# Cross-attention and quantised FFN: w_q ahead of x, all products of M ahead of the x transposes, VectorE's statistics in another order

## Chip, cores and metric

The kernel runs on one core of a Trainium2 chip. The metric is the device time of one execution in microseconds (us), as the median of several runs. Engines are named as in the profile: PE is TensorE (PEld its weight loads), DVE is VectorE, ACT is ScalarE, POOL is GpSimd, SP is SyncE.

## The reference

Two batches of 1024 tokens of width 256 go through a gated cross-attention with 77 context tokens, then through a feed-forward layer whose activations and weights are rounded to 8-bit codes.

```python
def xattn(x, context, ln_gamma, ln_beta, w_q, w_kv, w_out, b_out, gate):   # 16 heads of 64
    xn = layernorm(x) * ln_gamma + ln_beta
    q = (xn @ w_q).reshape(B, SQ, 16, 64)
    k, v = split(context @ w_kv)
    attn = softmax(einsum('bqhd,bkhd->bhqk', q * SCALE, k))
    out = einsum('bhqk,bkhd->bqhd', attn, v).reshape(B, SQ, 1024) @ w_out + b_out
    return out * tanh(gate)

x = x + tanh(g_xattn) * xattn(layernorm(x), ctx, ...)
x = x + tanh(g_ffn) * ffn(layernorm(x), ...)     # fake-quantised x, weights and hidden values
```

## The kernel before

The tokens are cut into 16 tiles of 128. Because there are only 77 keys, the kernel folds the weights into the keys once: **M** = w_q times K (per head), so that a tile's scores are one product of normalised x with M. In the same way **VW** = V times w_out. Both are kept as a high and a low fp16 half. All of this is the preparation, about the first 55 us; then a loop over the 16 tiles does scores, softmax and the weighted sum of VW; then comes the FFN.

The order of the work on each engine is written out by hand, one program per engine, and engines wait for each other by semaphores. Every engine works strictly in its own order, so an instruction that waits holds up all that stands behind it on that engine.

The preparation is a numbered list of jobs on PE, each of which fills one of the eight PSUM banks (`bank_of`), and each of which must be read before the bank is used again (`claim`):

- J_CTX: the context transposed; J_K (3 jobs): K for all heads, out of w_k; J_COL: gamma, beta and b_out as columns.
- J_WQ (4 jobs): w_q transposed. ACT copies each out of its bank.
- J_M (12 jobs, in pairs): the products of M (`scores_products`). ACT reads each bank as the high half, DVE then subtracts it as the low half (line 1014); only DVE's reading frees the bank.
- J_X0 to J_X3: x of four tiles each, normalised and transposed. `statistics(g)` on DVE takes mean and variance of group g (lines 903 to 909), `roots(g)` on ACT the square root, `deviations(a, z)` on DVE the negative mean and 1/root with one Newton step (lines 914 and 894 to 898, six instructions on at most 128x8 numbers), `normalised(g)` on POOL applies them (line 599), PE transposes (line 1277), `affine(g)` on ACT applies gamma and beta, and `low(g)` on POOL splits the result into halves (lines 567 and 569, two instructions each for two halves of the width).
- J_V (3 jobs): V out of w_v, copied by ACT; J_VT (12 jobs): the products of VW, read by ACT (`values`) and by DVE (`value_low_halves`, line 1003).

`front(i, ...)` on DVE takes the maxima of a tile's scores and subtracts them (lines 928 and 935), `softmax_sums` the sums of the exponentials and their reciprocals (lines 947 and 951); `normalise` and `low_half` on POOL (lines 581 and 589) finish the probabilities. `awake(n, bank)` on PE issues n matmuls of 512 columns whose result nobody reads (fillers).

Of the kernel before, what the change touches and what calls it, by code (L numbers as in the profile page):

```python
# [6 lines left out]
def flamingo_gated_cross_attention_then_quantised_ffn(  # L7
# [34 lines left out]
    P = 128  # L42
# [8 lines left out]
    KD = D // P  # L51
# [12 lines left out]
    NB3 = 3  # L64
# [8 lines left out]
    with ctx:  # L73
# [53 lines left out]
        small = sb("small", [P, 5], fp32)  # L127
# [24 lines left out]
        wq_sb = carve(KD * INNER).rearrange("p (i n) -> p i n", i=KD)  # L152
# [4 lines left out]
        vT = carve(PAIRS * B * KEYS).rearrange("p (r n) -> p r n", r=PAIRS)  # L157
# [46 lines left out]
        s_small = sem("small_loaded")  # L204
# [4 lines left out]
        s_wq = sem("wq_loaded")  # L209
# [99 lines left out]
        MJ = [slice(a + e, min(a + 6, H), 2) for a in range(0, H, 6) for e in range(2)]  # L309
# [2 lines left out]
        J_COL = J_K + len(KJ)  # L312
        J_WQ = J_COL + 1

        M_FIRST = 4
        J_M = J_WQ + 4
        J_X0 = J_M + M_FIRST
        J_V = J_M + KD * len(MJ) + KD
# [6 lines left out]
        def of_M(k):  # L325
            return J_M + k if k < M_FIRST else J_M + k + KD

# [9 lines left out]
        def bank(n):  # L337
            return banks[bank_of[n]]
# [11 lines left out]
        small_in = [g_xattn, gate, g_ffn, clip_x, clip_down]  # L350
# [101 lines left out]
        def _(sp):  # L452
# [3 lines left out]
            def load_x(g):  # L456
                sp.dma_start(x_sb[:, 4 * g:4 * g + 4, :], x_v[:, 4 * g:4 * g + 4, :]).then_inc(s_x[g], 16)

            sp.dma_start(ctx_sb, ctx_in.rearrange("b k d -> k b d")).then_inc(s_ctx, 16)
            for q, (a, z) in enumerate(((0, KJ[0][1]), (KJ[0][1], PAIRS))):  # L460
                sp.dma_start(wk_sb[:, :, P * a:P * z], kv_v[:, :, P * a:P * z]).then_inc(s_wk[q], 16)
            load_x(0)
            sp.dma_start(wq_sb, w_q.rearrange("(i p) n -> p i n", p=P)).then_inc(s_wq, 16)
            load_x(1)
            sp.dma_start(wv_sb, kv_v[:, :, INNER:2 * INNER]).then_inc(s_wv, 16)
            load_x(2)
# [213 lines left out]
        def _(act):  # L680
            for n, a in enumerate((ln_gamma, ln_beta, b_out)):
                act.dma_start(rows[KD * n:KD * n + KD, :], a.rearrange("(i p) -> i p", p=P)).then_inc(s_rows, 16)
            act.preload_act_table(ACT.Sqrt)
            for n, a in enumerate(small_in):
                act.dma_start(small[:, n:n + 1], a.rearrange("(a n) -> a n", a=1).to_broadcast([P, 1]))\
                    .then_inc(s_small, 16)

            def read(n, out, in_, func=ACT.Copy, **kw):

                act.wait_ge(s_job, n + 1)  # L690
                return act.activation(out, in_, func, **kw)  # L691

            def done(n, ins):
                ins.then_inc(s_read[bank_of[n]], 1)

            def projected(j0, dst, scale, qs):
                for q in qs:
                    a, z = KJ[q]
                    n = j0 + q
                    done(n, read(n, dst[:, a:z, :].rearrange("p r n -> p (r n)"),  # L700
                                 bank(n)[:, 0:(z - a) * B * KEYS], scale=scale))

            def affine(g):

                for i in range(KD):
                    q = KD * g + i
                    if q >= 4:
                        act.wait_ge(s_xlo, q - 3)
                    n = J_X[g] + i
                    done(n, read(n, xt[:, q % 4, :], bank(n)[:, :], ACT.Identity, scale=cols[:, i:i + 1],  # L710
                                 bias=cols[:, KD + i:KD + i + 1]))
# [28 lines left out]
            def roots(g):  # L740
                act.wait_ge(s_ve1, g + 1)
                act.activation(root[:, 0, 4 * g:4 * g + 4], var_e[:, 0, 4 * g:4 * g + 4], ACT.Sqrt).then_inc(s_root1, 1)
# [6 lines left out]
                    read(n, dst, permuted(n, MJ[q])).then_inc(s_vthi, 1)  # L749

            done(J_CTX, read(J_CTX, ctxT.rearrange("p i n -> p (i n)"), bank(J_CTX)[:, 0:KD * B * KEYS]))
            projected(J_K, kT, SCALE, range(3))
            done(J_COL, read(J_COL, cols[:, :], bank(J_COL)[:, 0:3 * KD]))
            roots(0)
            for q in range(4):
                n = J_WQ + q
                done(n, read(n, wqT[:, 2 * q:2 * q + 2, :].rearrange("p r n -> p (r n)"), bank(n)[:, :]))
            act.wait_ge(s_read[bank_of[J_COL]], reads(J_COL))
            for k, (q, i) in enumerate(PER_HEAD):
                if k == 2:  # L760
                    roots(1)
                if k == M_FIRST:
                    affine(0)
                n = of_M(k)
                read(n, M[:, 0, i, :, MJ[q], :], permuted(n, MJ[q])).then_inc(s_Mhi, 1)
            projected(J_V, vT, 1.0, range(3))
            roots(2)
            roots(3)
            act.wait_ge(s_small, 16 * len(small_in))
# [36 lines left out]
            with act.Fori(2, TILES // 2 - 1) as pair:  # L806
                i = act.snap(pair * 2)
# [74 lines left out]
        def _(dve):  # L882
# [17 lines left out]
            def statistics(g):  # L900
                dve.wait_ge(s_x[g], 16)
                for t in range(4 * g, 4 * g + 4):
                    ins = dve.bn_stats(st1[:, t, :], x_sb[:, t, :])  # L903
                link(ins, s_st1)
                for t in range(4 * g, 4 * g + 4):
                    ins = dve.bn_aggr(mv1[:, t, :], st1[:, t, :])
                link(ins, s_mv1)

                dve.tensor_scalar(var_e[:, 0, 4 * g:4 * g + 4], mv1[:, 4 * g:4 * g + 4, 1], 1.0 + EPS, EPS * EPS,
                                  ALU.mult, ALU.add).then_inc(s_ve1, 1)  # L910

            def deviations(a, z):
                dve.wait_ge(s_root1, z)
                dve.tensor_scalar(negmean[:, 4 * a:4 * z], mv1[:, 4 * a:4 * z, 0], -1.0, None, ALU.mult)\
                    .then_inc(s_negmean, 1)
                newton(0, 4 * a, 4 * z, s_rstd1)
# [20 lines left out]
            def front(i, par, base, first=False):  # L937
                maxima(i, par, 0, base)
                maxima(i, par, 1, base)
                shift(i, par, 0, base, first)  # L940
                maxima(i, par, 2, base)
                shift(i, par, 1, base, first)
                shift(i, par, 2, base, first)
# [61 lines left out]

            statistics(0)
            deviations(0, 1)
            statistics(1)
            for k, (q, i) in enumerate(PER_HEAD):
                n, hs = of_M(k), MJ[q]  # L1010
                if k == 4:
                    deviations(1, 2)
                dve.wait_ge(s_Mhi, k + 1)
                dve.tensor_tensor(M[:, 1, i, :, hs, :], permuted(n, hs), M[:, 0, i, :, hs, :], ALU.subtract)\  # L1014
                    .then_inc(s_read[bank_of[n]], 1)
            statistics(2)
            statistics(3)
            deviations(2, 4)
            front(0, 0, NB3, True)
            dve.wait_ge(s_bcol, B)  # L1020
            for b in range(B):
                dve.tensor_tensor(VWT[:, b, :, 1, HK], cols[:, 2 * KD:3 * KD], VWT[:, b, :, 0, HK], ALU.subtract)\
# [30 lines left out]
            with dve.Fori(2, TILES // 2) as pair:  # L1053
                i = dve.snap(pair * 2)
# [150 lines left out]
        def _(pe):  # L1205
# [9 lines left out]
            def awake(n, bk):  # L1215

                for _ in range(n):
                    pe.matmul(banks[bk][:, :], ident16[:, :], ident16[:, :].unsqueeze(1).to_broadcast([P, 4, P]),  # L1219
                              start=True, stop=True)  # L1220
# [82 lines left out]
                                            stop=a == 1 and j == JB - 1)  # L1303
                ins.then_inc(s_pv, 1)

            awake(1, 7)
            was_read(J_CTX)
            project(J_K, wk_sb)
            pe.wait_ge(s_rows, 16 * 3)
            pe.transpose(bank(J_COL)[:, 0:3 * KD], rows[:, :], ident[0:3 * KD, 0:3 * KD]).then_inc(s_job, 1)  # L1310

            awake(8, 7)
            pe.wait_ge(s_wq, 16)
            for q in range(4):
                n = J_WQ + q
# [53 lines left out]
            with pe.Fori(3, TILES // 2) as pair:  # L1369
                i = pe.snap(pair * 2)  # L1370
# [72 lines left out]
            for n in range(UNITS):  # L1443
                if n in (1, 2):
                    transposed_integers(n + 1)
                half, f, a = unit(n)
# [4 lines left out]
                for w, bk, s in ((0, n % 3, s_g), (KD, 3 + n % 3, s_u)):  # L1451
# [7 lines left out]
                    k = 0  # L1459
# [36 lines left out]
            n = 0  # L1496
            for cnk in range(4):
                half, a = cnk // 2, cnk % 2
# [55 lines left out]
```

## Time and profile before

| | us |
|---|---|
| median of 3 runs | 208.69 |
| lowest and highest | 207.24, 209.88 |
| the profiled execution | 210.23 |
| its span, first to last instruction | 208.4 |
| busy: PE, DVE, POOL, ACT | 187.8, 170.4, 144.1, 127.9 |

The profiled execution lies 1.5 us above the median, within the spread of the runs; its span leaves out 1.8 us before the first and after the last instruction. Busy shares are means over the preparation, the loop and the FFN, which have different limits, so the rows below are taken stretch by stretch.

### The profile page before, as it was taken

The page shows a single profiled execution, that of the slowest core. Times are in us where ns is not written, and L with a number is a line of the kernel's source. Part 1 is how long each engine was busy: PE and PEld are TensorE (multiplying, and loading weights), DVE is VectorE, ACT ScalarE, POOL GpSimd, SP SyncE. Part 2 cuts the span into 40 slices and gives each one's busy share as a digit, 9 for nine tenths or more (in the row PEclk, how much of TensorE's full clock was granted, in tenths as well). Part 3 has the DMA queues.
Part 4 walks back from the last instruction along what each step waited for, and adds up shares of the span by engine and source line. Part 5 has one row for each costly group of instructions (what it writes and reads, how often), then busy time and mean ns, then how long its engine had stood idle before and what let it go on. Part 6 is the DMA issues. An engine that isn't in the chain of part 4 may idle for free.

```text
span 208.4 us, 4374 instructions
## 1 busy us (share of the span) xinstructions
PE 187.8 (90%) x1329; PEld 131.5 (63%) x1332; DVE 170.4 (82%) x382; ACT 127.9 (61%) x262; POOL 144.1 (69%) x185
## 2 busy tenths in 40 slices
PE   4889598997799599999999999989999899998990
PEld 1858495754567367766777666756795544444880
DVE  0047998999998979897979969799968689897983
ACT  2127815939443566676696666955964689992910
POOL 4004730799899986976887768968727667585794
PEclk9999969999999879999999999999999999999999
DMA  5699990076645799987448978386556000000047
GB/s 128 225 386 363 299 291 6 3 127 127 128 83 106 145 164 215 212 198 153 97 94 209 208 145 205 71 157 126 109 119 190 0 2 0 0 3 0 0 155 251
DMA packets 68127, 28.66 MB, mean 138 GB/s; under 512 B 56177, under 2 KB 67089, under 8 KB 68113
## 3 DMA queue, kind: packets, MB, share of 16 engines
q1 hardware_dynamic: 67381, 28.48, 58.2%
q8 instruction: 8, 0.13, 0.3%
q10 hardware_dynamic: 732, 0.01, 0.2%
q14 instruction: 6, 0.05, 0.1%
HBM read 8.81 MB, written 2.10 MB: 52 GB/s over the span
## 4 chain that ended last, share of the span: by engine, by line
PE 55%; DVE 15%; DMA 10%; POOL 9%; ACT 5%; issue 4%; SPq 1%; POOLq 0%; ACTq 0%; DVEq 0%
PE bank L1302 20%; PE bank L1288 17%; DMA area<-in_L_xattn_w_q_dram 6%; PE bank L1462 5%; POOL M L675 4%; DMA PT<-area 3%; PE bank L1388 3%; PE bank L1241 3%; DVE area L1003 3%; POOL Ssb L581 2%; PE bank L1219 2%; DVE wmax L1030 2%; DVE sm L947 1%; DVE M L1014 1%; POOL area L589 1%
## 5 line engine op out<-in xcount | busy, mean ns | idle before, releaser
L1288 PE MATMUL bank<-M,xnT 128*128 (+2 forms) x288 | 52.8, 337 | 0.9 <-ACT area L691 0.7
L1302 PE MATMUL bank<-VW,PT 128*128 (+3 forms) x420 | 50.4, 279 | 2.9 <-DMA PT<-area 2.9
L581 POOL TENSOR_TENSOR Ssb<-Ssb,rs 128x385 f32<-128x385 f32 (+1 forms) x46 | 38.9, 874 | 14.8 <-DVE rs L951 14.8
L1302 PEld LDWEIGHTS bank<-VW,PT 128*128 128x128 f16 (+1 forms) x420 | 41.5, 100 | 11.4 <-issue 4.0
L589 POOL TENSOR_TENSOR area<-Ssb,area 128x385 f16<-128x385 f32 (+1 forms) x45 | 42.4, 972 | 1.3 <-ACT area L724 1.3
L1288 PEld LDWEIGHTS bank<-M,xnT 128*128 (+1 forms) x288 | 27.9, 98 | 21.7 <-ACT area L691 0.9
L724 ACT ACTIVATE area<-Ssb 128x385 f16<-128x385 f32 (+1 forms) x45 | 23.3, 543 | 14.8 <-POOL Ssb L581 14.3
L947 DVE TENSOR_REDUCE sm<-Ssb 128x5 f32<-128x385 f32 (+1 forms) x48 | 25.8, 572 | 6.1 <-ACT Ssb L738 5.7
L928 DVE TENSOR_REDUCE mx<-bank 128x5 f32<-128x385 f32 (+1 forms) x48 | 26.6, 576 | 3.5 <-PE bank L1288 3.1
L935 DVE TENSOR_TENSOR Ssb<-bank,mx 128x385 f32<-128x385 f32 (+1 forms) x48 | 26.3, 575 | 0.0
L738 ACT ACTIVATE Ssb<-Ssb 128x385 f32<-128x385 f32 (+1 forms) x48 | 22.5, 534 | 0.0
L691 ACT ACTIVATE area<-bank 128x462 f16<-128x462 f32 (+4 forms) x23 | 10.8, 532 | 18.0 <-PE bank L1241 11.2
L1462 PE MATMUL bank<-xnT,wT 128*128 128x512 bf16 x93 | 20.9, 379 | 0.7 <-ACT xnT L853 0.6
L1219 PE MATMUL bank<-ident 128*128 128x512 bf16 x67 | 16.9, 394 | 3.3 <-POOL ident_h L551 2.1
L661 POOL TENSOR_TENSOR area<-VW 128x512 f32<-128x512 f32 x12 | 15.2, 1274 | 6.3 <-ACT VW L869 6.3
L599 POOL TENSOR_SCALAR xc<-x_sb,negmean,rstd 128x256 f32<-128x256 f32 x16 | 8.7, 557 | 13.6 <-DVE rstd L898 13.5
L903 DVE BATCH_NORM_STATS2 st<-x_sb 128x6 f32<-128x256 f32 x16 | 5.6, 413 | 13.9 <-DMA x_sb<-in_x_dram 13.9
L1462 PEld LDWEIGHTS bank<-xnT,wT 128*128 128x128 bf16 x96 | 9.2, 98 | 11.1 <-issue 0.5
L1241 PE MATMUL bank<-area 128*128 128x154 f32 x64 | 12.6, 373 | 4.1 <-DVE M L1014 2.5
L730 ACT ACTIVATE mv<-mvp 128x2 f32 (+1 forms) x15 | 3.1, 204 | 20.6 <-DVE mvp L970 20.5
L863 ACT ACTIVATE VW<-bank,gus 128x512 f32<-128x512 f32 x22 | 14.5, 703 | 1.8 <-PE bank L1462 1.8
L1241 PEld LDWEIGHTS bank<-area 128*128 128x128 f32 x64 | 12.1, 256 | 4.9 <-issue 2.7
(141 smaller groups left out, 291.2 us busy)
## 6 DMA issues: line engine op xcount, KB each, us to landing
area<-blank SPq DMA_DIRECT2D x5, 512.0 KB, 3.7
x_sb<-in_x_dram SPq DMA_DIRECT2D x4, 512.0 KB, 14.8
out_dram<-M SPq DMA_DIRECT2D x6, 256.0 KB, 2.5
Ssb<-blank SPq DMA_DIRECT2D x1, 1280.0 KB, 6.2
area<-in_L_xattn_w_q_dram SPq DMA_DIRECT2D x1, 1024.0 KB, 13.0
area<-in_L_xattn_w_kv_dram SPq DMA_DIRECT2D x1, 1024.0 KB, 15.8
area<-in_L_xattn_w_out_dram SPq DMA_DIRECT2D x1, 1024.0 KB, 12.8
wdf<-in_L_ffn_w_down_dram SPq DMA_DIRECT2D x1, 704.0 KB, 5.9
```

Of the source, the lines that this page charges most:

```text
L581: pool.tensor_tensor(v, v, wide(rs, par, c), ALU.mult).then_inc(s_norm, 1)
L589: pool.tensor_tensor(P16[:, par, 1, a:z], Ssb[:, par, a:z], P16[:, par, 0, a:z], ALU.subtract)\
L724: act.activation(P16[:, par, 0, a:z], Ssb[:, par, a:z], ACT.Copy).then_inc(s_hi, 1)
L738: act.activation(part(par, c), part(par, c), ACT.Exp).then_inc(s_exp, 1)
L928: dve.tensor_reduce(mx[:, par, H0[c]:H0[c] + HB[c]], in_bank(c, base), AX.X, ALU.max).then_inc(s_max, 1)
L935: dve.tensor_tensor(heads(par, c), in_bank(c, base), top, ALU.subtract).then_inc(s_sub, 1)
L947: dve.tensor_reduce(sm[:, par, H0[c]:H0[c] + HB[c]], heads(par, c), AX.X, ALU.add).then_inc(s_sum, 1)
L1219: pe.matmul(banks[bk][:, :], ident16[:, :], ident16[:, :].unsqueeze(1).to_broadcast([P, 4, P]), start=True, stop=True)
L1241: ins = pe.matmul(bank(n)[:, (r - a) * B * KEYS:(r - a + 1) * B * KEYS], w[:, i, P * r:P * r + P], ctxT[:, i, :], start=i == 0, stop=i == ...
L1288: ins = pe.matmul(banks[base + c][:, 0:HB[c] * KEYS], xnT[:, a, kd, bass.ds(i * P, P)], rhs, start=k == 0, stop=k == 3 * KD - 1)
L1302: ins = pe.matmul(banks[6 + par][:, 0:D], PT[0:n, par, a, j, :], rhs, start=a + j + m == 0, stop=a == 1 and j == JB - 1)
L1462: ins = pe.matmul(banks[bk][:, :], wT[:, blk, w + i, :], xqT[:, i, 512 * cnk:512 * cnk + 512], start=k == 0, stop=k == KD * len(terms) - 1)
```

## The change

Nothing that is computed changes; only the order of instructions does, in the preparation.

```diff
-        M_FIRST = 4
+        M_FIRST = KD * len(MJ)
...
+            sp.dma_start(wq_sb, w_q.rearrange("(i p) n -> p i n", p=P)).then_inc(s_wq, 16)
             load_x(0)
-            sp.dma_start(wq_sb, w_q.rearrange("(i p) n -> p i n", p=P)).then_inc(s_wq, 16)
             load_x(1)
...
             act.preload_act_table(ACT.Sqrt)
-            for n, a in enumerate(small_in):
-                act.dma_start(small[:, n:n + 1], a.rearrange("(a n) -> a n", a=1).to_broadcast([P, 1]))\
-                    .then_inc(s_small, 16)
...
             done(J_CTX, read(J_CTX, ctxT.rearrange("p i n -> p (i n)"), bank(J_CTX)[:, 0:KD * B * KEYS]))
+            for n, a in enumerate(small_in):
+                act.dma_start(small[:, n:n + 1], a.rearrange("(a n) -> a n", a=1).to_broadcast([P, 1]))\
+                    .then_inc(s_small, 16)
             projected(J_K, kT, SCALE, range(3))
...
             for k, (q, i) in enumerate(PER_HEAD):
-                if k == 2:
-                    roots(1)
-                if k == M_FIRST:
-                    affine(0)
                 n = of_M(k)
                 read(n, M[:, 0, i, :, MJ[q], :], permuted(n, MJ[q])).then_inc(s_Mhi, 1)
-            projected(J_V, vT, 1.0, range(3))
+            affine(0)
+            projected(J_V, vT, 1.0, range(2))
+            roots(1)
+            projected(J_V, vT, 1.0, [2])
             roots(2)
             roots(3)
...
             deviations(0, 1)
-            statistics(1)
             for k, (q, i) in enumerate(PER_HEAD):
                 n, hs = of_M(k), MJ[q]
-                if k == 4:
-                    deviations(1, 2)
                 dve.wait_ge(s_Mhi, k + 1)
...
+            statistics(1)
+            deviations(1, 2)
             statistics(2)
             statistics(3)
+            front(0, 0, NB3, True)
             deviations(2, 4)
-            front(0, 0, NB3, True)
...
-            awake(1, 7)
+            awake(4, 7)
             was_read(J_CTX)
             project(J_K, wk_sb)
...
-            awake(8, 7)
+            awake(4, 7)
             pe.wait_ge(s_wq, 16)
```

`M_FIRST` is now 12, so `of_M` numbers all twelve products of M ahead of J_X0, and PE makes them before it transposes x of group 0. The banks of the jobs behind move with the numbers.

**VectorE, from the first statistics to the first scores.** st is bn_stats, M line 1014, nwt and rstd the Newton step. Before:

```order
L903 BN_STATS st<-x_sb 128x6 x4
L906 BN_AGGR mv<-st 128x2 x4
L909 TENSOR_SCALAR var_e<-mv 128x4
L1014 TENSOR_TENSOR M<-bank,M 128x2x3x77 x4
L914 TENSOR_SCALAR negmean<-mv 128x4
L894 RECIPROCAL rstd<-root 128x4
L895 TENSOR_TENSOR nwt<-rstd 128x4
L896 TENSOR_TENSOR nwt<-nwt,var_e 128x4
L897 TENSOR_SCALAR nwt<-nwt 128x4
L898 TENSOR_TENSOR rstd<-rstd,nwt 128x4
L1014 TENSOR_TENSOR M<-bank,M 128x2x3x77 x4
L1014 TENSOR_TENSOR M<-bank,M 128x2x2x77 x4
```

The same place in the changed kernel, behind the rstd of group 0:

```order
L1010 TENSOR_TENSOR M<-bank,M 128x2x3x77 x8
L1010 TENSOR_TENSOR M<-bank,M 128x2x2x77 x4
L902 BN_STATS st<-x_sb 128x6 x4
L905 BN_AGGR mv<-st 128x2 x4
L908 TENSOR_SCALAR var_e<-mv 128x4
L913 TENSOR_SCALAR negmean<-mv 128x4
L893 RECIPROCAL rstd<-root 128x4
L894 TENSOR_TENSOR nwt<-rstd 128x4
L895 TENSOR_TENSOR nwt<-nwt,var_e 128x4
L896 TENSOR_SCALAR nwt<-nwt 128x4
L897 TENSOR_TENSOR rstd<-rstd,nwt 128x4
```

The twelve subtractions of M are now one block, and both the statistics and the deviations of group 1 stand behind it.

**VectorE, around the first tile's scores.** Before, the deviations of groups 2 and 3 (128x8) stand ahead of the maxima:

```order
L914 TENSOR_SCALAR negmean<-mv 128x8
L894 RECIPROCAL rstd<-root 128x8
L895 TENSOR_TENSOR nwt<-rstd 128x8
L896 TENSOR_TENSOR nwt<-nwt,var_e 128x8
L897 TENSOR_SCALAR nwt<-nwt 128x8
L898 TENSOR_TENSOR rstd<-rstd,nwt 128x8
L928 TENSOR_REDUCE mx<-bank 128x6
L928 TENSOR_REDUCE mx<-bank 128x5
L935 TENSOR_TENSOR Ssb<-bank,mx 128x462
L928 TENSOR_REDUCE mx<-bank 128x5
L935 TENSOR_TENSOR Ssb<-bank,mx 128x385 x2
L1022 TENSOR_TENSOR area<-cols,area 128x2 x2
```

In the changed kernel:

```order
L927 TENSOR_REDUCE mx<-bank 128x6
L927 TENSOR_REDUCE mx<-bank 128x5
L934 TENSOR_TENSOR Ssb<-bank,mx 128x462
L927 TENSOR_REDUCE mx<-bank 128x5
L934 TENSOR_TENSOR Ssb<-bank,mx 128x385 x2
L913 TENSOR_SCALAR negmean<-mv 128x8
L893 RECIPROCAL rstd<-root 128x8
L894 TENSOR_TENSOR nwt<-rstd 128x8
L895 TENSOR_TENSOR nwt<-nwt,var_e 128x8
L896 TENSOR_SCALAR nwt<-nwt 128x8
L897 TENSOR_TENSOR rstd<-rstd,nwt 128x8
L1020 TENSOR_TENSOR area<-cols,area 128x2 x2
```

The six small instructions have moved behind the maxima and shifts of tile 0.

**ScalarE, in the changed kernel**, from the copy of the columns on:

```order
L688 ACTIVATE cols<-bank 128x6
L739 ACTIVATE root<-var_e 128x4
L688 ACTIVATE area<-bank 128x512 x4
L688 ACTIVATE M<-bank 128x2x3x77 x8
L688 ACTIVATE M<-bank 128x2x2x77 x4
L688 ACTIVATE area<-bank,cols 128x512 x2
L688 ACTIVATE area<-bank 128x462 x2
L739 ACTIVATE root<-var_e 128x4
L688 ACTIVATE area<-bank 128x308
L739 ACTIVATE root<-var_e 128x4 x2
```

The first root, that of group 0, stands where it stood, ahead of the four copies of w_q transposed (128x512). The root of group 1 has moved from among the copies of M to behind the second copy of V.

## Rows read from the trace of the kernel before

**Rows 1.** The chain that ended last, in order of time: start us, us, what.

```profile
2.72 13.01 DMA area<-in_L_xattn_w_q_dram
...
71.05 5.10 PE bank L1302 x30
```

**Rows 2.** Stretches: their us, then busy time of each engine, PEclk, DMA share, GB/s.

```profile
41.00:55.00 14.00, 10.98 (x85) 7.07 (x82) 13.86 (x24) 8.89 (x19) 13.74 (x22) 1.00 0.75 139
...
71.00:148.00 77.00, 76.24 (x558) 55.06 (x559) 68.63 (x163) 53.63 (x121) 62.24 (x71) 0.98 0.80 158
```

**Rows 3.** The same view, two stretches of the first loads.

```profile
5.00:10.40 5.40, 4.23 (x17) 4.22 (x18) 0.00 (x0) 0.98 (x2) 0.00 (x0) 1.00 0.69 222
10.40:15.80 5.40, 4.24 (x27) 2.85 (x26) 2.34 (x12) 1.26 (x4) 0.00 (x0) 1.00 1.03 388
```

**Rows 4.** Timeline, 13 to 20 us: start us, us, engine, line, operation, [idle before <-releaser].

```profile
13.09 1.41 DVE L903 BATCH_NORM_STATS2 st<-x_sb 128x6 f32<-128x256 f32 x4 [13.09 <-DMA x_sb<-in_x_dram]
...
15.15 0.21 ACT L742 ACTIVATE root<-var_e 128x4 f32<-128x4 f32 x1 [2.00 <-DVE var_e L909]
...
15.77 1.97 PE L1319 MATMUL bank<-ident,area 128*128 128x128 f32 x16 [1.16 <-DMA area<-in_L_xattn_w_q_dram]
...
16.46 2.06 ACT L691 ACTIVATE area<-bank 128x512 f32<-128x512 f32 x4 [1.11 <-PE bank L1319]
...
17.24 1.40 DVE L903 BATCH_NORM_STATS2 st<-x_sb 128x6 f32<-128x256 f32 x4 [0.80 <-DMA x_sb<-in_x_dram]
...
17.76 1.84 PE L1253 MATMUL bank<-area 64*128 64x154 f32 x24
...
19.52 2.28 DVE L1014 TENSOR_TENSOR M<-bank,M 128x462 f16<-128x462 f32 x4 [0.25 <-ACT M L691]
```

**Rows 5.** Timeline, 20 to 30 us.

```profile
21.64 0.61 POOL L567 CAST xnT<-area 128x512 f16<-128x512 f32 x1 [2.84 <-ACT area L691]
21.71 0.56 DVE L914 TENSOR_SCALAR negmean<-mv 128x4 f32<-128x4 f32 x1
...
24.30 1.00 DVE L898 TENSOR_TENSOR rstd<-rstd,nwt 128x4 f32<-128x4 f32 x1
...
25.22 3.81 DVE L1014 TENSOR_TENSOR M<-bank,M 128x462 f16<-128x462 f32 x8
25.48 2.17 POOL L599 TENSOR_SCALAR xc<-x_sb,negmean,rstd 128x256 f32<-128x256 f32 x4 [0.20 <-DVE rstd L898]
...
26.00 6.11 PE L1241 MATMUL bank<-area 128*128 128x154 f32 x32 [2.54 <-DVE M L1014]
...
28.95 1.39 DVE L903 BATCH_NORM_STATS2 st<-x_sb 128x6 f32<-128x256 f32 x4
```

**Rows 6.** Stretches on either side of PE's wait ahead of V, PE alone.

```profile
23.90:27.30 3.40, 1.30 (x10) 1.00 1.00 288
27.30:30.70 3.40, 3.40 (x15) 0.50 0.97 292
```

**Rows 7.** Timeline, 32 to 56 us.

```profile
32.92 0.20 ACT L742 ACTIVATE root<-var_e 128x4 f32<-128x4 f32 x1 [0.25 <-DVE var_e L909]
...
33.16 0.17 DVE L914 TENSOR_SCALAR negmean<-mv 128x8 f32<-128x8 f32 x1 [0.27 <-ACT root L742]
...
34.19 0.64 DVE L928 TENSOR_REDUCE mx<-bank 128x6 f32<-128x462 f32 x1
...
36.59 1.45 ACT L691 ACTIVATE area<-bank,cols 128x512 f32<-128x512 f32 x2 [1.66 <-PE bank L1277]
...
37.43 0.61 POOL L567 CAST xnT<-area 128x512 f16<-128x512 f32 x1 [9.78 <-ACT area L691]
...
37.59 0.55 DVE L1022 TENSOR_TENSOR area<-cols,area 128x2 f16<-128x2 f32 x2
...
38.62 2.28 DVE L1003 TENSOR_TENSOR area<-bank,area 128x462 f16<-128x462 f32 x4 [0.49 <-ACT area L691]
...
55.49 2.54 POOL L581 TENSOR_TENSOR Ssb<-Ssb,rs 128x462 f32<-128x462 f32 x3 [0.45 <-DVE rs L951]
```

## The prediction

> **What bounds the kernel now.** I read the chain that ended last first. From 71.05 us on it stays on PE [rows 1], and the stretch from 71 to 148 us shows PE busy 76.2 of 77 us [rows 2]. So whatever the preparation wins or loses arrives at the end one for one, as the moment at which this stage starts. Then I went back along the engines that feed it: from 41 to 55 us both DVE and POOL are busy nearly all the time, 13.9 and 13.7 of 14 us [rows 2]. At 55.49 POOL begins to normalise tile 1, and had waited for that just 0.45 us, for DVE's reciprocal of the sums [rows 7]. At this point the two are level. If DVE comes there earlier, POOL can use 0.45 us of it, unless its own work, which starts at 37.43 [rows 7], starts earlier too. If DVE comes later, all of it counts. DVE's own way there is unbroken from line 1003 at 38.62 on [rows 2, 7]. So the question is when DVE gets to that instruction in the changed kernel.
>
> **1. w_q ahead of x.** Before, x of group 0 was in at 13.09 and w_q at 15.73 (2.72 + 13.01) [rows 1, 4]. The two change places; the bytes are the same, so w_q lands at about 14.3 (0.5 MB at 388 GB/s [rows 3] is 1.4 us less) and x at 15.7 at most. The loads of the five small inputs, 128 packets of 4 bytes each, are issued some 3 us later, behind ACT's first copy. Between 5 and 10.4 us the DMA engines moved 222 GB/s at a busy share of 0.69, after it 388 at 1.03 [rows 3]. If the small packets were the cause and went quite out of the way, 5.4 us x (388 - 222) GB/s = 0.9 MB more would pass, and x would land 2.3 us sooner, at 13.4. But they only move within the same stretch. I take 15.4, with 13.4 and 15.7 as ends. The Trainium skill, "DMA: Bandwidth & Descriptors", section "Queues, rings and completion order", says that each DMA engine takes turns between its queues packet by packet; by this rule small packets do stand between large ones, which speaks for the lower end, and a sum by it alone would be the third rival's. No row here shows single turns.
>
> **2. Where the early w_q gets stuck.** PE transposes w_q from 14.4 on, in 1.97 us [rows 4], to 16.3. But ACT works in order, and ahead of its four copies of w_q still stands the root of group 0, which needs the statistics of x. Before, from x's landing to the end of that root it took 15.36 - 13.09 = 2.27 us, and the copies then waited until 16.46 for PE [rows 4]. Now: 15.4 + 2.27 = 17.7, two copies (half of 2.06 [rows 4]) 18.7, and so the first products of M at 18.75 instead of 17.76. From there to DVE's first subtraction it is 19.52 - 17.76 = 1.76 us [rows 4]: 20.5, **1.0 us later than before**. The early w_q wins nothing, and M now pays for the later x.
>
> **3. M in one block.** The twelve subtractions are 2.28 + 3.81 = 6.1 us [rows 4, 5], so DVE ends them at 26.6; before, at 25.22 + 3.81 = 29.03. PE makes 24 of the 64 products in 1.84 us [rows 4], all in 4.9, and keeps ahead. What goes is a stall: before, the six small instructions of group 1's deviations stood between 21.80 and 25.22, 3.4 us [rows 4, 5], where the same six took 34.19 - 33.16 = 1.0 us with POOL idle [rows 7]. The first began at 21.71 while POOL was in its line 567, and both ended together (21.64 + 0.61 and 21.71 + 0.56); the last took 1.00 us for 128x4 numbers [rows 5].
>
> **4. What stands behind M now.** The statistics of group 1: two groups took 28.95 to 32.92 [rows 5, 7], so 2.0 us each. Before, those of group 1 ran from 17.24 [rows 4], in time that DVE waited away; now they are on the path: 28.6. Their root, 0.25: 28.85, if ACT has the second part of V out. PE gets to V at about 24.8, behind M and the eight transposes of x; V took 6.11 us, of which 3.4 ran at a clock of 0.50 [rows 5, 6], so 4.4 at the full clock, and two of its three parts are read by 28.6. The deviations of group 1, 1.1 us with POOL just through its `low(0)`: 29.95. The statistics of groups 2 and 3, 3.9 us, and 0.3 for one line 909 that may meet POOL's line 599 (2.17 us long [rows 5]): **34.1**. Then maxima and shifts of tile 0, whose scores are there by then: 37.59 - 34.19 = 3.4 us [rows 7], 37.5.
>
> **5. The deviations of groups 2 and 3 move into POOL's work.** ACT's last root comes at 34.15, then a table load, two gates and two columns; before, ACT was free for `affine(1)` at 36.59 - 1.66 = 34.93, 2.0 us behind the root at 32.92 [rows 7]. So `affine(1)` begins at 36.15 and POOL's `low(1)` 0.84 us later (37.43 - 36.59 [rows 7]), at 37.0. Before, POOL was idle when these six instructions ran, as part of its wait of 9.78 us [rows 7]; now they start at 37.5, half a us into `low(1)`, much as group 1's did (21.71 against 21.64 [rows 5]). There DVE came free with the end of POOL's fourth instruction, 24.30 + 1.00 = 25.30, 3.65 us behind POOL's start [rows 5]. So I price them to the end of `low(1)`: 40.65, 3.2 us. The lower bound is the 1.0 us of [rows 7]. With the b_out columns (0.55 us [rows 7]) DVE reaches line 1003 at 41.2, against 38.62: **2.6 us later**. 
>
> **6. From there to the loop.** DVE's work to the sums of tile 1 is the same and unbroken, so the 2.6 us stay. POOL has `normalised(2)`, `normalised(3)` and tile 0 in between and starts them at its old time, so it now waits for DVE: 55.49 + 2.6. Everything behind shifts, to the start of the loop at 73.7. PE had 2 us of waiting there, enough to hide small losses of its own.
>
> **Fillers and small loads.** Three more fillers ahead of K, four fewer ahead of w_q, and ACT's first copy a little sooner. Price nothing: K was done before w_q's landing at 15.73, and still is before 14.3, so the wait for w_q hides it; without that cover it would be three matmuls, well under 1.5 us.
>
> **Sum.** +1.0 (first subtraction), -3.4 (stalled deviations out of M), +2.0 (statistics of group 1), +1.35 (their root and deviations), +0.3 (line 909), -1.3 (32.89 to 34.19: root and deviations no longer ahead of tile 0), +3.2 (the same inside `low(1)`), -0.5 (the wait for ACT at 38.62): 2.6 us. The profiled execution would go from 210.23 to 212.8, and the median, 1.5 us under it, from 208.69 to **211.3**. With the ends of step 1, and 0.5 for a meeting of engines that falls otherwise, this case alone is 210.3 to 212.6.
>
> **Rivals.**
> - *The second collision does not happen*: POOL's `low(1)` starts after the deviations, or the six slip through between its instructions. For: the two starts are only 0.5 us apart in my sum. Against: both hang on the same event, the last statistics, so a shift moves both. Then 2.6 - 2.2 = 0.4 us: 209.1.
> - *The clock, slower by more than 2%.* PE would now sit idle from 16.3 to 18.75, 2.4 us. Before, after 2.54 us of wait ahead of V, the granted clock was 0.50 from 27.3 to 30.7, that is 1.2 instead of 2.4 GHz [rows 5, 6]. If that follows here, M's products (4.9 us) lose up to 1.7 us, PE and not DVE paces M, and V's reading moves with it; a second such wait stands ahead of group 2's transposes, which need DVE's line 1003. Price 1 to 3 us: 213.2 as its middle value. It decides somewhere between the 1.16 us ahead of w_q [rows 4], which left the clock at 1.00, and the 2.54.
> - *The loads come in early.* If the small packets were what held the loads back, x lands at 13.4 to 14.2 and DVE is 0.6 to 1.4 us late: 209.7. With the first rival as well it would be at the limit that POOL sets, -0.45: 208.2. I see no way to more.
>
> **Chances.** The forecast 0.50, no second collision 0.15, the clock 0.22, early loads 0.13. Range: the two cheap rivals down to 208.9, the clock up to 214.2; left out are a real gain and both of the clock's losses together. About 2% (4.2 us) is what a measurement of this kernel tells from no change. Faster by more: 0.03, since POOL's limit forbids it. Slower by more, over 212.9: most of the clock's case and a little of the forecast's upper end, 0.23. Within: 0.74.
>
> **What would show it.** DVE's first subtraction of M at about 20.5; ACT's four copies of w_q behind a root that ends at 17.7, with PE idle ahead of M; twelve subtractions without a gap; among the 128x8 deviations instructions of 0.5 to 1.1 us instead of 0.17; DVE's first subtraction of VW near 41.2; POOL's second normalisation released by DVE after a wait of 2 us or more; the loop at 73.7. The prediction is wrong if x lands near 13 us, if the deviations take 1 us, or if POOL comes late for a reason of its own.

## The result, and the profile after

The changed kernel took 213.67 us in the median of 20 executions (209.50 to 215.54), the kernel before 209.39 (206.63 to 210.40) on the same chip. The comparison gives a ratio of 1.0134, 95% interval 1.0085 to 1.0184: slower, by less than 2%. The ratio of the two medians is 1.020, because the comparison leaves executions out that lie over 1.5% above a kernel's fastest one, which here leaves 6 of the changed kernel's 20, the profiled one not among them. The forecast was +2.6 us (1.0125) with 211.3 us, the range up to 214.2. So the sign and the size of the ratio were right, and the median, 4.3 us above that of the kernel before, is nearer to the rival of the clock (213.2). The profiled execution went from 210.23 to 214.08 us (span 208.4 to 212.3), 3.9 us; the trace accounts for all of it.

The last chain first. Columns: start us, us, what. These pieces answer to [rows 1]; they are the changed kernel's path from 12 to 60 us.

```profile
2.71 12.59 DMA x_sb<-in_x_dram
...
15.32 1.42 DVE st L902 x4
...
17.38 0.21 ACT root L739
...
18.77 6.13 PE bank L1251 x64
...
25.93 3.17 PE bank L1239 x24
...
29.13 0.56 ACT area L688
...
59.37 0.96 POOL Ssb L581
```

The path no longer begins with w_q, as in [rows 1], but with x, which lands late; it goes through the root that ACT makes ahead of its w_q copies, then through PE's products of M and of V, and from ACT's second copy of V and the root behind it (29.68) through DVE's deviations and statistics. DVE's own way through the M block was as long to within 0.2 us: it had the statistics of group 1 at 29.48, ACT was through with V at 29.69. The stretch that [rows 1] begin with at 71.05 (here called the loop's start) begins at 74.93. Behind it the spans are alike, 137.4 us both (212.3 - 74.93, 208.4 - 71.05).

The loads and the start, answering to [rows 3, 4]; timeline of the changed kernel.

```profile
12.82 1.91 PE L1317 MATMUL bank<-ident,area 128*128 128x128 f32 x16
...
15.32 1.41 DVE L902 BATCH_NORM_STATS2 st<-x_sb 128x6 f32<-128x256 f32 x4 [15.32 <-DMA x_sb<-in_x_dram]
...
17.38 0.21 ACT L739 ACTIVATE root<-var_e 128x4 f32<-128x4 f32 x1 [5.00 <-DVE var_e L908]
17.50 2.04 ACT L688 ACTIVATE area<-bank 128x512 f32<-128x512 f32 x4
...
18.77 6.13 PE L1251 MATMUL bank<-area 64*128 64x154 f32 x64 [4.04 <-ACT area L688]
...
21.17 1.19 DVE L1010 TENSOR_TENSOR M<-bank,M 128x462 f16<-128x462 f32 x2 [2.50 <-ACT M L688]
...
22.64 4.91 DVE L1010 TENSOR_TENSOR M<-bank,M 128x462 f16<-128x462 f32 x10 [0.29 <-ACT M L688]
```

w_q was in at 11.5 (its load was issued at 2.20 and took 9.3 us), and PE had it transposed at 14.7, yet nothing came of it: ACT waited 5.00 us for the variance of x, whose data landed at 15.32, and PE then 4.04 us for ACT.

The same kernel in stretches, PE alone, answering to [rows 6]: us, busy time (matmuls), granted clock, DMA share, GB/s.

```profile
15.60:19.00 3.40, 0.23 (x3) 1.00 1.07 374
19.00:22.40 3.40, 3.40 (x30) 0.50 1.10 348
...
36.10:39.50 3.40, 1.24 (x14) 1.00 0.01 2
39.50:42.90 3.40, 2.48 (x8) 0.50 0.00 0
42.90:46.30 3.40, 3.40 (x22) 0.50 0.04 8
```

Behind the 4.04 us of waiting the granted clock was 0.50, its lower level of 1.2 GHz, while M began. From 39.5 on it was so again, for 6.8 us, behind PE's wait of 2.21 us for ACT ahead of its products at 38.26; the wait for DVE's line 1002 (0.92 us, to 42.69) lies inside it.

The place of the second collision, answering to [rows 7]. Timeline.

```profile
38.18 0.61 POOL L567 CAST xnT<-area 128x512 f16<-128x512 f32 x1 [4.26 <-ACT area L688]
...
38.28 0.54 DVE L913 TENSOR_SCALAR negmean<-mv 128x8 f32<-128x8 f32 x1
...
38.87 1.16 POOL L569 TENSOR_TENSOR xnT<-area,xnT 128x512 f16<-128x512 f32 x1
38.95 1.10 DVE L894 TENSOR_TENSOR nwt<-rstd 128x8 f32<-128x8 f32 x1
...
39.97 0.62 POOL L567 CAST xnT<-area 128x512 f16<-128x512 f32 x1
40.09 0.52 DVE L895 TENSOR_TENSOR nwt<-nwt,var_e 128x8 f32<-128x8 f32 x1
...
40.64 0.17 DVE L896 TENSOR_SCALAR nwt<-nwt 128x8 f32<-128x8 f32 x1
40.67 1.16 POOL L569 TENSOR_TENSOR xnT<-area,xnT 128x512 f16<-128x512 f32 x1
...
40.85 1.00 DVE L897 TENSOR_TENSOR rstd<-rstd,nwt 128x8 f32<-128x8 f32 x1
41.77 0.41 POOL L608 MEMSET area<- 128x376 f16 x1
41.77 0.23 DVE L1020 TENSOR_TENSOR area<-cols,area 128x2 f16<-128x2 f32 x2
41.91 1.17 DVE L1002 TENSOR_TENSOR area<-bank,area 128x462 f16<-128x462 f32 x2
```

Each of the four long DVE instructions began while one of POOL's ran, and ended with it: 38.82 and 38.79, 40.05 and 40.03, 40.61 and 40.59, 41.85 and 41.83. The one that began 0.03 us ahead of POOL's took 0.17. The six took 3.57 us, against 1.08 of the same six in the profile before.

### The profile page after: what moved, and what is told of

Its sections match the earlier page's. It is cut to its first block, busy times and chain, and to the rows that moved or that the text cites. A ratio compares the mean times of both kernels' runs of the same rounds, so it can differ in the third digit from the quotient of the medians.

```text
span 212.3 us, 4372 instructions
## 1 busy us (share of the span) xinstructions
PE 187.6 (88%) x1328; PEld 130.0 (61%) x1331; DVE 170.9 (81%) x382; ACT 128.1 (60%) x262; POOL 144.1 (68%) x185
## 4 chain that ended last, share of the span: by engine, by line
PE 54%; DVE 14%; DMA 11%; POOL 9%; ACT 4%; issue 4%; SPq 1%; POOLq 0%; ACTq 0%; DVEq 0%
PE bank L1300 19%; PE bank L1286 15%; DMA x_sb<-in_x_dram 6%; DMA PT<-area 5%; PE bank L1460 5%; PE bank L1251 5%; POOL M L675 4%; PE bank L1386 3%; POOL Ssb L581 2%; PE bank L1217 2%; DVE st L902 2%; DVE wmax L1028 2%; PE bank L1239 1%; POOL area L589 1%; ACT VW L862 1%
## 5 line engine op out<-in xcount | busy, mean ns | idle before, releaser
L1300 PE MATMUL bank<-VW,PT 128*128 (+3 forms) x420 | 48.9, 273 | 4.0 <-DMA PT<-area 4.0
L1300 PEld LDWEIGHTS bank<-VW,PT 128*128 128x128 f16 (+1 forms) x420 | 40.4, 97 | 12.3 <-issue 5.1
L1217 PE MATMUL bank<-ident 128*128 128x512 bf16 x66 | 18.2, 422 | 3.3 <-POOL ident_h L551 2.1
L688 ACT ACTIVATE area<-bank 128x462 f16<-128x462 f32 (+4 forms) x23 | 10.8, 526 | 15.3 <-PE bank L1239 7.6
L1251 PE MATMUL bank<-area 64*128 64x154 f32 x128 | 12.8, 361 | 7.2 <-ACT area L688 6.3
L902 DVE BATCH_NORM_STATS2 st<-x_sb 128x6 f32<-128x256 f32 x16 | 5.6, 414 | 15.3 <-DMA x_sb<-in_x_dram 15.3
L1251 PEld LDWEIGHTS bank<-area 64*128 64x128 f32 x128 | 11.6, 238 | 9.0 <-issue 8.9
## 6 DMA issues: line engine op xcount, KB each, us to landing
area<-in_L_xattn_w_out_dram SPq DMA_DIRECT2D x1, 1024.0 KB, 14.7
```

The lines of the kernel that those rows point to most:

```text
L1251: ins = pe.matmul(bank(n + e)[:, k * B * KEYS:(k + 1) * B * KEYS], left[o:o + DH, h // 2, P * i:P * i + P], right[o:o + DH, h // 2, :], st ...
L1300: ins = pe.matmul(banks[6 + par][:, 0:D], PT[0:n, par, a, j, :], rhs, start=a + j + m == 0, stop=a == 1 and j == JB - 1)
```

## The experiments

**Theory.** The loss has two parts: the early w_q is held up by the root of group 0, while x pays for it (steps 1 and 2), and the deviations of groups 2 and 3 fall into `low(1)` (step 5). **Rivals:** it is the clock behind PE's new waits, and the order of instructions matters only by them; or it is the loads alone, w_q and x having changed places. Ratios are to the kernel before in the same session.

### One part of the change undone

**Deviations ahead of the first tile's front again.**

```diff
-            front(0, 0, NB3, True)
             deviations(2, 4)
+            front(0, 0, NB3, True)
```

> The changed kernel, with the deviations of groups 2 and 3 put back ahead of tile 0's maxima. Theory (they collide with POOL's low(1)): they take 1.0 us instead of 3.6, DVE waits 0.25 for their root, and the first subtraction of VW comes 1.0 to 2.0 us earlier than at 41.91; time 1.7 us below the changed kernel, 1.1 us above the kernel before. Rival (POOL is late for reasons of its own): the deviations are short, but the second normalisation starts at 59 us as in the changed kernel, time unchanged. Rival (the small instructions are slow by themselves): still 0.5 to 1.1 us each.

Timeline of this kernel:

```profile
36.03 0.17 DVE L913 TENSOR_SCALAR negmean<-mv 128x8 f32<-128x8 f32 x1 [0.27 <-ACT root L739]
...
40.39 2.26 DVE L1002 TENSOR_TENSOR area<-bank,area 128x462 f16<-128x462 f32 x4
```

The six take 1.09 us again, though x landed 0.5 us later than in the changed kernel; line 1002 comes 1.5 us sooner and the loop at 73.23, 1.7 sooner. The time was 212.23 us against 209.21, ratio 1.0135 (1.0069 to 1.0202). The median is 1.4 us under the changed kernel's; the two ratios cannot be told apart.

**The root of group 0 behind the w_q copies.** Only ACT's order changes:

```diff
-            roots(0)
             for q in range(4):
                 n = J_WQ + q
                 done(n, read(n, wqT[:, 2 * q:2 * q + 2, :]...
+            roots(0)
```

> The changed kernel, with the root of group 0 moved behind ACT's four copies of w_q. Theory (ACT's order makes the early w_q useless): the copies begin near 13.5 us instead of 17.5, PE starts M's products before 15.5, and DVE's first subtraction follows right behind its own statistics and deviations of group 0 at about 18.7 instead of 21.17; time 2.2 us below the changed kernel, within 1 us of the kernel before. Rival (x's landing paces everything anyway): the first subtraction moves by less than 0.7 us and the time by less than 0.5.

Timeline of this kernel:

```profile
13.42 1.91 PE L1317 MATMUL bank<-ident,area 128*128 128x128 f32 x16
...
15.36 3.42 PE L1251 MATMUL bank<-area 64*128 64x154 f32 x48
...
18.72 3.36 DVE L1010 TENSOR_TENSOR M<-bank,M 128x462 f16<-128x462 f32 x6
```

PE's products of M follow its transposes without the wait of 4.04 us, and DVE subtracts from 18.72 instead of 21.17: the root was the stopper. The loop starts at 72.22, 2.7 us sooner. The median is 212.10, 1.6 us under the changed kernel's, but the ratio 1.0156 (1.0096 to 1.0216) shows no gain. That the profile's 2.7 us reach the time is thus not shown by this run.

**x of group 0 ahead of w_q again**, everything else as in the change:

```diff
-            sp.dma_start(wq_sb, w_q.rearrange("(i p) n -> p i n", p=P)).then_inc(s_wq, 16)
             load_x(0)
+            sp.dma_start(wq_sb, w_q.rearrange("(i p) n -> p i n", p=P)).then_inc(s_wq, 16)
```

> The changed kernel, with x of group 0 loaded ahead of w_q again; all else as changed. Theory: x lands by 13 us, w_q by 15.5, the root no longer holds up ACT, M's first subtraction at about 19.3 instead of 21.17; time 1.5 to 2 us below the changed kernel, and the collision of the deviations with POOL stays. Rival (the order of the loads does not matter, since the small packets set it): x still lands past 14.5 and the time moves by less than 0.5.

A stretch and the timeline of this kernel:

```profile
5.00:10.40 5.40, 5.40 (x30) 4.96 (x29) 0.58 (x2) 0.66 (x2) 0.00 (x0) 1.00 0.96 349
```

```profile
9.81 1.41 DVE L902 BATCH_NORM_STATS2 st<-x_sb 128x6 f32<-128x256 f32 x4 [9.81 <-DMA x_sb<-in_x_dram]
...
12.62 1.97 PE L1317 MATMUL bank<-ident,area 128*128 128x128 f32 x16 [0.18 <-DMA area<-in_L_xattn_w_q_dram]
```

One line moved brings 209.08 us against 209.21, ratio 1.0005 (0.9965 to 1.0045): the loss is gone. x lands at 9.81, 5.5 us sooner than in the changed kernel, and w_q at 12.6, only 1.1 later. It is also 3.3 us sooner than before the change, and by the same SP order; what else differs ahead of it is the five small loads. The second collision is still there (3.56 us from 33.16 on), covered by the earlier x. Taken alone this run would fit the rival of the loads too; what speaks against that one is the next run, level with w_q still first, and the deviations moved by themselves, further down.

**Both orders mended, w_q still first.** The first two edits together.

> The changed kernel with the deviations ahead of tile 0's maxima and the root behind the copies of w_q. Theory: both prices come off, 3.5 to 4 us below the changed kernel, 0.5 to 1 us below the kernel before, where POOL's 0.45 us of slack sets the limit unless its low(1) also starts earlier. Rival (one of them hides the other): no more than the larger of the two single gains, 2.2 us.

209.36 us against 209.21, ratio 1.0008 (0.9973 to 1.0043), loop at 70.76. Here the two edits together do give the time back that neither did alone by its ratio. I had expected it a little under the kernel before; it is level.

### One part of the change alone, on the kernel before

**Only the five small loads**, moved behind ACT's first copy:

```diff
-            for n, a in enumerate(small_in):
-                act.dma_start(small[:, n:n + 1], ...).then_inc(s_small, 16)
...
             done(J_CTX, read(J_CTX, ...))
+            for n, a in enumerate(small_in):
+                act.dma_start(small[:, n:n + 1], ...).then_inc(s_small, 16)
```

> The kernel before with one part of the change: the five small loads issued behind ACT's first copy. Theory (their 4-byte packets take turns with the large ones and had slowed the first loads from 388 to 222 GB/s): x of group 0 lands at 10 to 10.5 instead of 13.09 and w_q at 12.5 to 13 instead of 15.73; M starts 2 to 3 us earlier, but DVE must wait for x of group 1 ahead of its first subtraction, which comes 1 to 2 us earlier; time 0.5 to 1.5 us below the kernel before. Rival (the first loads are slow for another reason, and in the changed kernel it is the order that helped): both land within 0.5 us of before, time unchanged.

The first stretch as in [rows 3], then the timeline:

```profile
5.00:10.40 5.40, 4.96 (x18) 4.61 (x19) 0.00 (x1) 0.56 (x1) 0.00 (x0) 1.00 0.93 344
```

```profile
10.40 1.40 DVE L903 BATCH_NORM_STATS2 st<-x_sb 128x6 f32<-128x256 f32 x4 [10.40 <-DMA x_sb<-in_x_dram]
...
14.48 1.91 PE L1319 MATMUL bank<-ident,area 128*128 128x128 f32 x16
...
18.17 2.28 DVE L1014 TENSOR_TENSOR M<-bank,M 128x462 f16<-128x462 f32 x4
```

Between 5 and 10.4 us the loads now move 344 GB/s instead of 222, x lands at 10.40 instead of 13.09. But PE reaches w_q only at 14.48, without a wait: the eight fillers ahead of it, which cost nothing while w_q came at 15.7, now do. The time is 209.08 us against 209.63, ratio 0.9975 (0.9944 to 1.0005): 1.5 us sooner at the loop, and hardly to be measured.

**Only the deviations behind the front**, the opposite of the first edit:

```diff
-            deviations(2, 4)
             front(0, 0, NB3, True)
+            deviations(2, 4)
```

> The kernel before with one part of the change: the deviations of groups 2 and 3 moved behind tile 0's maxima and shifts. Theory (they meet POOL's low(1)): they take 3.5 us instead of 1.09, DVE's first subtraction of VW comes at 41.5 instead of 38.62, the loop starts 2.5 to 3 us later, time 2.5 to 3 us above the kernel before. Rival (POOL's low(1) and the rest leave room): they take 1 us and the time rises by 0.5 at most.

Timeline of this kernel:

```profile
37.29 0.61 POOL L567 CAST xnT<-area 128x512 f16<-128x512 f32 x1 [9.73 <-ACT area L691]
37.45 0.48 DVE L914 TENSOR_SCALAR negmean<-mv 128x8 f32<-128x8 f32 x1
...
39.96 1.00 DVE L898 TENSOR_TENSOR rstd<-rstd,nwt 128x8 f32<-128x8 f32 x1
...
41.02 2.26 DVE L1003 TENSOR_TENSOR area<-bank,area 128x462 f16<-128x462 f32 x4
```

3.51 us in place of 1.08, line 1003 at 41.02 instead of 38.62, the loop at 74.45 instead of 71.05. 212.19 us against 209.63, ratio 1.0096 (1.0054 to 1.0138). This single swap is slower, with all loads where they were: the collision is shown, on its own. It does not end with the 2.40 us at line 1003: from there to the second reciprocal DVE takes 1.0 us more than before, beside a granted clock of 0.51 from 42.8 to 46.2 and 0.3 us more in line 1031 (see below).

### What is left when both faults are taken out

**x ahead of w_q, and deviations ahead of the front**; the rest of the change stays.

> The changed kernel with x of group 0 loaded ahead of w_q again and the deviations of groups 2 and 3 ahead of tile 0's maxima. If both prices are what they measured alone: VW's first subtraction at about 35, the second reciprocal of sums at 52.5, loop start at 68.5 and 1.5 to 2 us below the kernel with x first, so 207.2 us. Rival (behind x first, something else paces, since its 1.8 us lead at VW had shrunk to 0.8 at the second reciprocal): less than 0.7 us below it.

207.50 us against 209.63, ratio **0.9895 (0.9856 to 0.9933)**: faster than before. Line 1002 starts at 35.48 and the loop at 68.47, 2.6 us sooner than before. POOL at its second normalisation:

```profile
52.91 2.54 POOL L581 TENSOR_TENSOR Ssb<-Ssb,rs 128x462 f32<-128x462 f32 x3 [0.46 <-DVE rs L950]
```

It starts 2.6 us sooner than in [rows 7], and its wait for DVE is the same 0.46. So POOL was no limit here: what it does ahead of that starts sooner too when DVE is sooner.

This run beside the one with the five small loads alone also shows that the rest of the change is a gain. x lands at the same time in both (10.4), and what differs is M in one block with group 1's statistics behind it, ACT's order, and the fillers, four ahead of w_q instead of eight. The two ratios lie apart, and so do the medians, by 1.6 us. Of the 1.7 us by which line 1002 is sooner (35.48 against 37.14), 1.3 are there at the first subtraction of M already (16.91 against 18.17), where fewer fillers let PE begin sooner. M in one block was not run by itself, so its own price is not shown.

**The same with ten fillers in PE's order behind the first pair of VW's products**, in PE's wait for ACT:

```diff
             value_pair(0)
+            awake(10, 2)
             value_pair(1)
```

> The same as best, with ten fillers behind the first pair of VW's products, where PE waited 2 us for ACT and the granted clock then fell to 0.50 near 38 to 42 us. Theory (the half clock there is what lets tile 1's scores and DVE slip): no stretch at 0.50 between 34 and 50 us, 0.5 to 1 us below best. Rival (PE is not paced there): same time as best within 0.3 us.

Stretches, PE alone:

```profile
34.70:38.10 3.40, 3.23 (x27) 1.00 0.00 0
38.10:41.50 3.40, 3.40 (x22) 1.00 0.73 119
```

The kernel without them had the clock at 0.50 from 34.7 to 38.1 (not near 38 to 42, as I had noted). Now it is 1.00, from line 1002 to the second reciprocal DVE takes 15.99 us instead of 17.1, the loop starts at 66.97. But only 0.28 of these 1.1 us lie where the clock was low, ahead of line 1028 (10.55 us instead of 10.83). The other 0.84 are a single instruction, line 1029, a TENSOR_SCALAR on 128x12 numbers. Without the fillers:

```profile
49.51 1.16 POOL L569 TENSOR_TENSOR xnT<-area,xnT 128x512 f16<-128x512 f32 x1
...
49.69 1.01 DVE L1029 TENSOR_SCALAR wscale<-wmax 128x12 f32<-128x12 f32 x1
```

With them:

```profile
47.98 1.15 POOL L569 TENSOR_TENSOR xnT<-area,xnT 128x512 f16<-128x512 f32 x1
...
49.05 0.17 DVE L1029 TENSOR_SCALAR wscale<-wmax 128x12 f32<-128x12 f32 x1
```

It is the collision of the deviations once more, at another place: started inside POOL's line 569, it ended with it (50.70 and 50.67). With the fillers POOL's `low(2)` comes 1.5 us sooner, DVE only 0.6, and line 1029 starts just as that line ends (49.05 and 49.13). So the theory was right that the fillers pay, but mostly not by the way that it named. 206.79 us, ratio **0.9867 (0.9827 to 0.9907)**, the lowest ratio of the study; with the kernel above the intervals overlap, the medians differ by 0.7.

**Six more fillers ahead of group 2's transposes.**

```diff
+            pe.wait_ge(s_sub, 3 * 2)
+            awake(6, NB3)
             for i in range(KD):
                 transposed_x(2, i)
```

> The same as best_fill, with six more fillers ahead of the transposes of x of group 2, where PE waited 2 us for DVE's subtractions of VW and the clock then fell to 0.50 from 46.2 to 49.7 us. Theory (PE is nearly the limit between there and the loop): the clock stays at 1.00 and the time falls by 0.3 to 0.8 us. Rival (POOL and DVE set the loop's start, PE has room): time as before within 0.3 us.

The clock stays at 1.00 up to 202.9 us, the mean of each of nine executions lies between 0.996 and 1.000, and the time does not follow: 206.72 us, ratio 0.9906 (0.9867 to 0.9946). The loop starts no sooner (67.19 against 66.97), and the chain into it now runs over POOL and the DMA that transposes the probabilities, no longer over PE. So in this kernel the full clock there bought nothing that could be measured.

**The fillers in the changed kernel itself**, in both of its new waits:

```diff
+            was_read(J_K + 1)
+            awake(18, 5)
             scores_products(range(0, M_FIRST, 2))
...
             value_pair(0)
+            awake(10, 2)
             value_pair(1)
```

> The changed kernel with 18 fillers between the w_q transposes and the products of M, where PE sat idle for 4 us, and 10 behind the first pair of VW's products. Theory (part of the changed kernel's loss is the granted clock, 0.50 at 19.0 to 22.4 and 39.5 to 46.3 us): the clock stays at 1.00 in both places, the first subtraction comes at 20.5 instead of 21.17, and the time is 0.7 to 1.3 us below the changed kernel; the collision (3.5 us for the deviations) stays. Rival (the clock costs nothing that counts there): time unchanged within 0.4 us.

Stretches, PE alone:

```profile
18.80:22.20 3.40, 3.15 (x48) 1.00 1.12 352
...
40.60:44.00 3.40, 1.69 (x20) 1.00 0.01 2
44.00:47.40 3.40, 3.40 (x13) 0.50 0.54 104
```

The first loss is gone: from x's landing (15.61) to the first subtraction (20.81) it is 5.20 us instead of 5.85, which sizes it at 0.65 there. By line 1002 it is 0.96 (25.63 from x's landing instead of 26.59), for M runs without a gap too, in 6.00 us instead of 6.4. The second only moved, to 44.0 to 47.4, behind PE's wait of 1.83 us for line 1002. Ratio 1.0178 (1.0128 to 1.0228), median 212.29: inconclusive against 1.0134 and 213.67.

**The clock over all executions** does show. The mean granted clock of each was recorded. Of sixty executions of the kernel before, taken beside these kernels, the 17 at 0.992 or more took 208.3 us in the mean, the 16 between 0.979 and 0.984 took 210.1. The median clock of those 60 is 0.988, that of the 20 of the changed kernel 0.971; its three at 0.987 or 0.988 took 209.5 to 211.6 us, its fourteen under 0.975 took 213.7 in the mean. So the changed kernel has the lower clock in most executions, those around its median among them. But two of the fourteen took only 211.4 and 211.6 us, and the run with fillers above, at 0.982 to 0.995, is in the median still 3.2 us above the kernel before: the clock is only a part of the loss. The order of cause is not settled by this, since a wait that lasts longer for another reason can go with a lower clock as well.

## Why the prediction was right, and where not

**Step 1, w_q ahead of x: x right, w_q wrong.** x at 15.3, forecast 15.4. But w_q came at 11.5, forecast 14.3, and the argument that small packets "only move within the same stretch" failed. Moving them behind ACT's copy by itself lifted 222 GB/s to 344, and in the changed kernel it was so too:

```profile
5.00:10.40 5.40, 3.93 (x25) 3.06 (x24) 0.00 (x0) 0.56 (x1) 0.00 (x0) 1.00 0.94 338
10.40:15.80 5.40, 4.33 (x33) 3.48 (x31) 0.47 (x2) 1.05 (x3) 0.00 (x0) 1.00 0.86 298
```

The stretch behind it fell from 388 to 298 GB/s, as the small loads came there (197 GB/s at a busy share of 0.67 from 10.4 to 13.1 us): x, now behind w_q, lay in it and gained nothing. With x ahead of w_q both were in by 12.6. By the rule of the Trainium skill, "DMA: Bandwidth & Descriptors", section "Queues, rings and completion order", that the DMA engines take turns between queues packet by packet, this was to be expected; the rates agree with it (222 GB/s with the small loads beside the large ones, 344 without), single turns no run shows. The right time for x came from two errors that cancel: the loads were faster than I took them, and w_q took all of the gain.

**Step 2, held up by the root: right.** Forecast root's end 17.7, measured 17.59; first products 18.75, measured 18.77. The first subtraction came at 21.17 instead of 20.5. The 0.67 us are the half clock of the first stretch, which the run with fillers sizes at 0.65.

**Steps 3 and 4: right, 1.3 us short.** M took 6.4 us, forecast 6.1, and ended at 27.55 instead of 26.6; with the fillers ahead of it M began 0.65 us sooner behind x and took 6.00, so this miss goes with the clock. The statistics of group 1 took the 2.0 us of the forecast. Their deviations took 1.74 us instead of 1.1, since `low(0)` was still running when the first began (0.87 us instead of 0.17), and line 908 met nothing, which gives 0.3 back. So the last variance was done at 35.41, forecast 34.1: +0.95 from M, +0.65 and -0.3.

**Step 5, the collision: right, in mechanism and size.** `low(1)` began at 38.18, forecast 37.0 (the 1.3 us of step 4), the deviations 0.1 us behind it, forecast 0.5; its four instructions took the 3.65 us of the forecast, and the last deviation ended with the last of them. It goes by the place: in every run in which the deviations of groups 2 and 3 stand ahead of the front they take 1.08 or 1.09 us, in every one with them behind it, inside `low(1)`, 3.51 to 3.57. The Trainium skill, "SBUF — State Buffer", section "Who interferes with whom", has a DVE instruction with two SBUF inputs wait for POOL instructions that read SBUF but not for those that only write. The trace agrees: the columns of line 1020 took 0.23 us for two beside POOL's memset, where the two took 0.55 beside `low(1)` in [rows 7]. Not only instructions with two inputs waited: the negative mean, with one, took 0.54 us beside POOL instead of 0.17, and line 1029 1.01. My sum had kept the 0.55 for them; they cost the path 0.15.

**Step 6: right but for 0.6 us.** Line 1002 at 41.91 was forecast for 41.2: the 1.3 us of step 4 less 0.1 ahead of `low(1)` and 0.4 at the columns. From there to the second reciprocal it took 17.1 us instead of 16.5: 0.3 ahead of line 1028, beside the half clock from 39.5 to 46.3, and 0.3 in line 1029, 1.01 us instead of 0.71, which in both kernels meets POOL's line 569, here 0.3 us earlier in its course. My sum had "the same and unbroken" there and no term for either. Forecast 2.6, plus 0.7, plus 0.6, is the profile's 3.9. The wait of POOL did not grow to 2 us; it was 0.46 (line 581 at 59.37), and 0.45 to 0.52 in all kernels, since `low(2)` and its normalisation of tile 0 move with DVE. The forecast of the loop did not rest on the size of that wait, but one sentence did: "limit that POOL sets, -0.45: 208.2. I see no way to more". It fell: the loop started up to 4.1 us sooner than before, and the ratio went to 0.987. That the ratio of the changed kernel, 1.0134, lies so close to the forecast's 1.0125 is in part luck, for the path that I summed is 1.3 us short of the profile's.

**Fillers, "price nothing": right for this change only.** With four fillers ahead of w_q PE took it up at 12.8, 1.3 us behind its landing. With eight it is 14.48. The cover that I named was w_q's own lateness, which the small loads had made.

**The rivals.** No second collision: refuted. The clock, given 0.22: it came true ahead of M, at 0.96 us by line 1002, and PE and ACT came level with DVE there, as it said. The second time it lay not ahead of group 2's transposes but behind PE's wait for ACT, and cost some 0.3 us. Together 1.3 us in the profiled execution, the low end of its 1 to 3 us. In the profiled execution the forecast and this rival held together, which my chances had kept apart. Early loads: half true, the loads were earlier but w_q took it all.

## What to carry to other kernels

Ahead of moving a load forward, look in the consumer's in-order queue for what stands in front of its first use: here one small root that needed the other load made the early one worthless, while the load it overtook set the end. Place small vector work where the engine that it collides with, here POOL, waits, and not where it has just started: the same six instructions cost 1.1 or 3.5 us by the place alone, and one further down 0.17 or 1.01. When an edit moves one engine, look again at what the other now meets. And keep tiny loads behind the large ones that someone waits for, then look again at fillers that were free only because the data was late.

## What the runs showed of the hardware

- Five loads of 128 packets of 4 bytes each, 2.6 KB in all, issued ahead of time beside the large first loads, held these to 222 GB/s instead of 338 to 349 over 5.4 us, and x back by 2.7 us.
- TENSOR_SCALAR and TENSOR_TENSOR instructions of DVE on 128x4 to 128x12 numbers that began well inside a cast or TENSOR_TENSOR of POOL on 128x512 ended 0.02 to 0.03 us behind it, after 0.5 to 1.1 us; the same ones took 0.17 elsewhere. The reciprocal between them took 0.17 to 0.20 in either place. Two on 128x2 numbers took 0.23 us beside a memset of POOL.
- Behind PE's wait of 2.54 us in the kernel before the granted clock was 0.50 from 27.3 to 30.7 us, behind that of 4.04 us in the changed kernel from 19.0 to 22.4. With 18 fillers in the latter wait it was 1.00 from 18.8 to 22.2.
- Of sixty executions of one and the same program, the 17 at a mean granted clock of 0.992 or more and the 16 at 0.979 to 0.984 lay 1.8 us of 209 apart. Which of the two follows the other is not shown.
